# Loading b1 first, the weight in quarters, and C1 built quarter by quarter in a two-adapter residual kernel

### What does this kernel compute?

```python
def layer0(x, ids, weight, bias, A, Bw):          # A: [32, 16, 512], Bw: [32, 512, 16]
    h = einsum('bsd,brd->bsr', x, A[ids])
    return einsum('bsd,od->bso', x, weight) + bias + einsum('bsr,bor->bso', h, Bw[ids])

def layer1(x, A, B, ids):                          # A: [8, 512, 16], B: [8, 16, 512]
    Bx = einsum('bni,bri->bnr', x, B[ids])
    return einsum('bnr,bor->bno', Bx, A[ids]) * 1.0

x = x + layer0(x, itok_B_6_15, ...)
x = x + layer1(x, l1_A, l1_B, itok_B_3_7)
```

### What was edited?

Two warm-up products go from the start to a place behind `w_fill(0)`. SyncE issues `b1` first, then the weight in four quarters, then block 0 of `x`, `bw`, `a`, block 1 of `x`, `a1`, block 2, and behind them the ids and the bias, which ScalarE issued before. `a1` is spread over 128 partitions and zeroed first by VectorE; its copy by rank is split between GpSimd and ScalarE, and GpSimd makes its half behind the bias product. The chunks of the weight are laid out by VectorE for three quarters and by GpSimd for the last. C1 has one bank and is accumulated quarter by quarter. The first half of block 0's base product goes behind the turns of `bw` and of block 1, and the second half is split so that two chunks go without the down columns ahead of `wait_d(0)`.

```diff
-WARM_UPS = 8
+WARM_UPS = 6
+FILLERS = 2
...
-            load_w(0)
+            sp.dma_start(b1_rows[:, :], l1_b.rearrange("n r d -> (n r) d")).then_inc(b1_in, 16)
+            for oc in range(C):
+                sp.dma_start(w_rows[:, oc, :], w_view[:, oc, :]).then_inc(w_in[oc], 16)
             load_x(0)
-            load_w(1)
-            sp.dma_start(b1_rows[:, :], l1_b.rearrange("n r d -> (n r) d")).then_inc(b1_in, 16)
             sp.dma_start(bw_rows[:, :, :], lora_b.rearrange("n (c p) r -> (n c) p r", p=P)).then_inc(bw_in, 16)
-            sp.dma_start(a1_rows[:, :, :], l1_a.rearrange("n (c p) r -> (n c) p r", p=P)).then_inc(a1_in, 16)
+            sp.dma_start(a_rows[:, :, :], lora_a.rearrange("(g n) r d -> (n r) g d", g=C)).then_inc(a_in, 16)
             load_x(1)
-            sp.dma_start(a_rows[:, :, :], lora_a.rearrange("(g n) r d -> (n r) g d", g=C)).then_inc(a_in, 16)
+            sp.wait_ge(a1_zeroed, 1)
+            sp.dma_start(a1_rows[bass.ds(0, N1 * C, step=P // (N1 * C)), :, :],
+                         l1_a.rearrange("n (c p) r -> (n c) p r", p=P)).then_inc(a1_in, 16)
             load_x(2)
+            for layer, ids_of in ((L0, ids0), (L1, ids1)):
+                sp.dma_start(ids_all[:, layer, :, :]...).then_inc(ids_all_in, 16)
+            sp.dma_start(bias_all[:, :], ...).then_inc(bias_in, 16)
...
-            sp.wait_ge(a1_by_rank_ready, 1)
+            sp.wait_ge(a1_by_rank_ready, 2)
...
@@ gpsimd
-            pool.wait_ge(a1_in, 16)
-            nc.gpsimd.tensor_copy(a1_by_rank[:, :, :], a1_rows[:, :, :].rearrange("p o r -> p r o")).then_inc(a1_by_rank_ready, 1)
             pool.wait_ge(bias_in, 16)
             pool.wait_ge(b1_in, 16)
             nc.gpsimd.tensor_tensor(out=bias_b1_terms[:, :], in0=b1_rows[:, :], in1=bias_all[:, :],
                                     op=ALU.mult).then_inc(bias_b1_step, 1)
+            pool.wait_ge(a1_in, 16)
+            nc.gpsimd.tensor_copy(a1_by_rank[:, R // 2:R, :],
+                                  a1_rows[:, :, R // 2:R].rearrange("p o r -> p r o")).then_inc(a1_by_rank_ready, 1)
...
@@ tensor
+            def down(k, chunks):
+                half, at = U_AT[k % 2]
+                for c in chunks:
+                    for x_part, d_part in HALVES:
+                        nc.tensor.matmul(bank_of(k, half)[:, at:at + P], xt[:, k % 2, c, x_part, :],
+                                         wd[:, d_part, c, D_AT[k % 2]:D_AT[k % 2] + P],
+                                         start=False, stop=True, skip_group_check=True)
...
-            for oc in (0, 1):
-                w_fill(oc)
-            x_fill(0)
-            for oc in (2, 3):
-                w_fill(oc)
             ... (b1 is turned first)
-            wait_x(0)
-            wait_drained(pe, "w1")
-            base(0, range(C), halves=[0])
+            w_fill(0)
+            keep_warm(FILLERS)
             wait_drained(pe, "b1")
-            pe.wait_ge(w_chunked, C)
-            c1_chunk(0)
-            c1_chunk(1)
+            c1_part(0)
+            w_fill(1)
+            w_fill(2)
+            c1_part(1)
+            w_fill(3)
+            c1_part(2)
+            x_fill(0)
+            c1_part(3)
             pe.wait_ge(bw_in, 16)
             ... (turns of bw)
             x_fill(1)
+            wait_x(0)
+            wait_drained(pe, "w1")
+            base(0, range(C), halves=[0])
+
             wait_drained(pe, "w3")
-            c1_chunk(2)
-            c1_chunk(3)
             wait_drained(pe, "bw3")
             ... (G, turns of a)
             base(1, range(C), halves=[1])
             x_fill(2)
+            wait_drained(pe, "c1")
+            base(0, [0, 1], halves=[1], with_d=False, group_check=False)
+            wait_d(0)
+            down(0, [0, 1])
+            base(0, [2, 3], halves=[1], group_check=False)
             wait_drained(pe, "a3")
-            wait_d(0)
-            base(0, range(C), halves=[1])
             wait_d(1)
             base(1, range(C), halves=[0])
...
@@ scalar
             xt_high(1)
-            c1_high(1)
-            wait_drained(act, "c1_1")
+            act.wait_ge(a1_in, 16)
+            copy(a1_by_rank[:, 0:R // 2, :], a1_rows[:, :, 0:R // 2].rearrange("p o r -> p r o")).then_inc(a1_by_rank_ready, 1)
+            wait_drained(act, "c1")
             select(0, L1, first[0, L1])
...
@@ vector
             nc.vector.memset(warm[:, :], 0.0).then_inc(warm_ready, 1)
+            nc.vector.memset(a1_rows[:, :, :], 0.0).then_inc(a1_zeroed, 1)
```

More of the change, by code:

```diff
@@ L56, in two_lora_layers @@
         bw_rows = sb("bw_rows", [P, P, R])
-        a1_rows = sb("a1_rows", [N1 * C, P, R])
+        a1_rows = sb("a1_rows", [P, P, R])
         b1_rows = sb("b1_rows", [P, D])
@@ L75, in two_lora_layers @@
         bw_by_rank = sb("bw_by_rank", [P, R, P])
-        a1_by_rank = sb("a1_by_rank", [N1 * C, R, P])
+        a1_by_rank = sb("a1_by_rank", [P, R, P])
         row_ends = sb("row_ends", [P, GROUPS, ROW - D])
@@ L124, in two_lora_layers @@
         ids_in, ids_all_in, a_in, bw_in = sem("ids_in"), sem("ids_all_in"), sem("a_in"), sem("bw_in")
-        w_in = [sem("w_in_first"), sem("w_in_second")]
+        w_in = [sem(f"w_in_{oc}") for oc in range(C)]
         a1_in, b1_in, bias_in = sem("a1_in"), sem("b1_in"), sem("bias_in")
@@ L135, in two_lora_layers @@
         rows_step, rows_ready, warm_ready = sem("rows_step"), sem("rows_ready"), sem("warm_ready")
+        a1_zeroed = sem("a1_zeroed")
         filled, act_drained, dve_drained = sem("filled"), sem("act_drained"), sem("dve_drained")
-        w_plus, w_chunked, ids_f_ready = sem("w_plus"), sem("w_chunked"), sem("ids_f_ready")
+        w_plus, ids_f_ready = sem("w_plus"), sem("ids_f_ready")
+        w_chunked = [sem(f"w_chunked_{oc}") for oc in range(C)]
         bias_b1_step, bias_b1_ready = sem("bias_b1_step"), sem("bias_b1_ready")
@@ L147, in two_lora_layers @@
         y_ready = sem("y_ready")
-        FILL_BANK = {"w0": 1, "w1": 2, "w2": 5, "w3": 6, "b1": 0, "c1_0": 4, "bw0": 0, "bw1": 1, "bw2": 2,
-                     "bw3": 5, "c1_1": 6, "g": 0, "a0": 1, "a1": 2, "a2": 5, "a3": 4}
+        FILL_BANK = {"b1": 0, "w0": 1, "w1": 2, "w2": 5, "w3": 6, "c1": 4, "bw0": 0, "bw1": 1, "bw2": 2,
+                     "bw3": 5, "g": 6, "a0": 1, "a1": 2, "a2": 5, "a3": 0}
         FILLS = list(FILL_BANK)
-        ACT_DRAINS = ["w0", "w1", "w2", "w3", "c1_0", "c1_1", "g", "a0", "a1", "a2", "a3"]
-        DVE_DRAINS = ["w0", "w1", "b1", "w2", "w3", "bw0", "bw1", "bw2", "bw3", "c1_0", "c1_1",
-                      "a0", "a1", "a2", "a3"]
+        ACT_DRAINS = ["w0", "w1", "w2", "w3", "c1", "g", "a0", "a1", "a2", "a3"]
+        DVE_DRAINS = ["b1", "w0", "w1", "w2", "w3", "bw0", "bw1", "bw2", "bw3", "c1", "a0", "a1", "a2", "a3"]
         def fill_of(name):
@@ L177, in store_by_rank @@
             view = by_rank_dram[row:row + n * R, c * P:(c + 1) * P].rearrange("(n r) o -> n r o", r=R)
-            queue.dma_start(view, by_rank_part[bass.ds(c, n, step=C), :, :]).then_inc(table_stored, 16)
+            step = P // n
+            queue.dma_start(view, by_rank_part[bass.ds(c * step // C, n, step=step), :, :]).then_inc(table_stored, 16)
         block = ctx.enter_context(nc.Block())
@@ L193, in _ @@
             w_view = weight.rearrange("(c p) d -> p c d", p=P)
-            def load_w(half):
-                oc = slice(half * C // 2, (half + 1) * C // 2)
-                sp.dma_start(w_rows[:, oc, :], w_view[:, oc, :]).then_inc(w_in[half], 16)
-            load_w(0)
+            sp.dma_start(b1_rows[:, :], l1_b.rearrange("n r d -> (n r) d")).then_inc(b1_in, 16)
+            for oc in range(C):
+                sp.dma_start(w_rows[:, oc, :], w_view[:, oc, :]).then_inc(w_in[oc], 16)
             load_x(0)
-            load_w(1)
-            sp.dma_start(b1_rows[:, :], l1_b.rearrange("n r d -> (n r) d")).then_inc(b1_in, 16)
             sp.dma_start(bw_rows[:, :, :], lora_b.rearrange("n (c p) r -> (n c) p r", p=P)).then_inc(bw_in, 16)
-            sp.dma_start(a1_rows[:, :, :], l1_a.rearrange("n (c p) r -> (n c) p r", p=P)).then_inc(a1_in, 16)
+            sp.dma_start(a_rows[:, :, :], lora_a.rearrange("(g n) r d -> (n r) g d", g=C)).then_inc(a_in, 16)
             load_x(1)
-            sp.dma_start(a_rows[:, :, :], lora_a.rearrange("(g n) r d -> (n r) g d", g=C)).then_inc(a_in, 16)
+            sp.wait_ge(a1_zeroed, 1)
+            sp.dma_start(a1_rows[bass.ds(0, N1 * C, step=P // (N1 * C)), :, :],
+                         l1_a.rearrange("n (c p) r -> (n c) p r", p=P)).then_inc(a1_in, 16)
             load_x(2)
+            for layer, ids_of in ((L0, ids0), (L1, ids1)):
+                sp.dma_start(ids_all[:, layer, :, :].rearrange("p k b -> p (k b)"),
+                             ids_of.rearrange("(a k) -> a k", a=1).to_broadcast([P, B])).then_inc(ids_all_in, 16)
+            sp.dma_start(bias_all[:, :], bias.rearrange("(a n) -> a n", a=1).to_broadcast([P, D])).then_inc(bias_in, 16)
             sp.wait_ge(bw_by_rank_ready, 2)
```

(71 more changed lines are left out.)

### What did one profiled run look like?

How to read it: one execution, slowest core, us unless ns; L and a number is a source line. 1 busy time by engine, 2 the same in 40 slices (tenths; PEclk the granted TensorE clock), 3 DMA queues, 4 the chain that set the end, 5 groups by cost and what they waited for, 6 DMA issues and landing times.

```text
span 98.7 us, 2292 instructions
## 1 busy us (share of the span) xinstructions
PE 90.6 (92%) x656; PEld 89.1 (90%) x656; DVE 62.4 (63%) x118; ACT 56.9 (58%) x189; POOL 62.0 (63%) x128
## 2 busy tenths in 40 slices
PE   5963899999599999999999999999999999999980
PEld 5953799999499998999999999999999999999970
DVE  0105979745408637787876859587775958686360
ACT  3160356269529877694947748494856749490210
POOL 6683009982076799999695958567595957718500
PEclk9999999999999999999999999999999999999999
DMA  2999999965788257999999289995537182620205
GB/s 21 363 339 383 207 342 309 268 187 164 189 214 258 92 137 223 236 323 235 214 256 264 106 230 243 230 238 211 100 144 201 46 234 45 203 106 0 106 0 212
DMA packets 16304, 19.45 MB, mean 197 GB/s; under 512 B 1413, under 2 KB 11525, under 8 KB 16133
## 3 DMA queue, kind: packets, MB, share of 16 engines
q1 hardware_dynamic: 14576, 13.71, 48.1%
q0 software_dynamic: 1280, 5.28, 21.1%
q10 hardware_dynamic: 436, 0.33, 1.0%
HBM read 13.47 MB, written 5.84 MB: 196 GB/s over the span
## 4 chain that ended last, share of the span: by engine, by line
PE 82%; DMA 7%; DVE 4%; ACT 2%; issue 2%; SPq 1%; DVEq 0%; ACTq 0%
PE psum L384 55%; PE psum L421 11%; DMA w_rows<-in_L_cond_base_weight 7%; PE psum L413 4%; PE psum L461 4%; PE psum L368 4%; DVE table_rounded L628 3%; PE psum L451 2%; PE psum L361 1%; DVE y L667 1%; ACT row_ends L536 1%; ACT table_rounded L536 1%; ACT wd L536 0%; PE psum L395 0%; SPq L187 0%
## 5 line engine op out<-in xcount | busy, mean ns | idle before, releaser
L384 PE MATMUL psum<-wd,xt 128*128 128x256 f32 (+1 forms) x384 | 62.3, 311 | 1.5 <-ACT wd L536 1.1
L384 PEld LDWEIGHTS psum<-wd,xt 128*128 128x128 f32 x384 | 56.4, 188 | 1.9 <-issue 1.9
L536 ACT ACTIVATE wd<-table_rounded 128x128 fp32r x128 | 27.6, 297 | 15.5 <-PE psum L384 13.2
L333 POOL TENSOR_TENSOR up_rows<-gathered_rows,up_rows 128x512 fp32r<-128x512 f32 x16 | 20.6, 1289 | 14.8 <-ACT up_rows L536 14.8
L316 POOL DMA_INDIRECT gathered_rows<-by_rank,rows x16 | 15.9, 993 | 6.6 <-DMA by_rank<-row_ends 4.0
L628 DVE TENSOR_TENSOR xt<-psum,xt 128x512 fp32r<-128x512 f32 x16 | 11.0, 690 | 6.4 <-ACT xt L536 6.4
L635 DVE STREAM_TRANSPOSE psum<-x_squares 128x512 f32<-128x512 f32 x13 | 14.4, 1107 | 0.0
L421 PE MATMUL psum<-up_rows,u_sel 128*128 128x256 f32 x96 | 14.3, 285 | 0.0
L421 PEld LDWEIGHTS psum<-up_rows,u_sel 128*128 128x128 f32 x96 | 12.8, 190 | 0.2
L647 DVE STREAM_TRANSPOSE psum<-psum 128x128 f32<-128x128 f32 x16 | 5.3, 330 | 11.7 <-PE psum L384 11.6
L326 POOL TENSOR_TENSOR g_sel<-gathered_rows,batch_mask 128x16 f32<-128x16 f32 x64 | 12.1, 228 | 0.8 <-DMA gathered_rows<-by_rank,rows 0.6
(11 more groups left out here) (56 smaller groups left out, 68.6 us busy)
## 6 DMA issues: line engine op xcount, KB each, us to landing
out<-y SPq DMA_DIRECT2D x15, 256.0 KB
x_squares<-in_x SPq DMA_DIRECT2D x8, 256.0 KB, 6.4
w_rows<-in_L_cond_base_weight SPq DMA_DIRECT2D x2, 512.0 KB, 5.1
bw_rows<-in_L_cond_lora_B_w SPq DMA_DIRECT2D x1, 1024.0 KB, 10.7
a_rows<-in_L_cond_lora_A_w SPq DMA_DIRECT2D x1, 1024.0 KB, 14.7
by_rank<-bw_by_rank SPq DMA_DIRECT2D x4, 256.0 KB
x_squares<-in_x SPq DMA_DIRECT2D x8, 128.0 KB, 3.2
x_rows<-in_x SPq DMA_DIRECT2D x3, 256.0 KB, 11.5
```

Source lines behind the costliest of these rows:

```text
L333: nc.gpsimd.tensor_tensor(out=up_rows[:, k % 2, LO, :], in0=gathered_rows[:, k % GATHERS, 0:D], in1=up_rows[:, k % 2, HI, :], op=ALU.subtr ...
L384: last = nc.tensor.matmul(bank_of(k, half)[:, start:end], xt[:, k % 2, c, x_part, :], wd[:, w_part, c, col:col + end - start], start=(c == ...
L536: return nc.scalar.activation(dst, src, ACT.Copy)
```

### How fast was the old version?

| | before |
|---|---|
| median of 3 runs | 99.7 us (99.51 to 99.75) |
| the profiled execution's own time | 100.56 us |
| its span in the profile | 98.7 us |
| TensorE busy | 90.6 us (92%) |
| VectorE, ScalarE, GpSimd busy | 62.4, 56.9, 62.0 us |
| chain that ended last | PE 82%, DMA 7%, DVE 4%, ACT 2% |
| TensorE's longest waits in the set-up | 2.5 us (until 8.93), 0.4 us (until 10.97), 1.1 us (until 27.06) |
| granted TensorE clock | full throughout |

### What was expected?

TensorE was taken to bound the kernel, busy for 90.6 of 98.7 us. Half a microsecond from its late set-up plus half from the late gather made 1.0 us over 99.7: 100.7 us, range 98.6 to 102.0.

### What happened to the run time?

Run time went up by 0.65%.

| | before | after |
|---|---|---|
| median | 99.75 us (99.32 to 100.74, 20 runs) | 100.59 us (99.85 to 102.61, 20 runs) |
| ratio | | 1.0065 (1.0034 to 1.0096): slower |
| the profiled execution's own time | 100.56 us | 100.96 us |
| its span | 98.7 us | 98.8 us |
| TensorE busy in the span | 90.6 us | 92.2 us |

A forecast was written before the change was run, and what follows sets the result against it.

The forecast's parts named there:

- both terms of the sum: In the set-up: TensorE net half a microsecond late, and the late gather adding another half microsecond.
- the landing of block 1 of x: In the set-up's loads: block 1, now behind a, lands at 17.3 us and TensorE waits there about 2 us.
- G ends near 23.1: TensorE in the set-up: after waiting for block 1 it needs 0.5 + 1.7 + 3.6 us, ending G near 23.1 instead of 22.1.
- TensorE's own path: TensorE's set-up work, held by block 1 of x: net half a microsecond late.
- The split of block 0's half product: At TensorE's wait for the selected down columns: splitting this product gives back about 0.5 us.
- The second path: GpSimd's bias product and half a1 copy, then stores (near 22.7) and gather (near 29): 2 us later, adding half a microsecond.
- Its slack of about 1 us: On the path from the a1 copy to the first gather: about 1 us of the 2 us delay costs nothing.
- The sum, 0.5 + 0.5: Half a microsecond from TensorE plus half from the late gather: 1.0 us slower, against 99.7.
- The strongest way to the other side: Set-up: block 1 lands by 16 us, gathers stay within slack, filled gap gains about 1.2 us: 98.5 us; chance of faster 0.32.
- The fillers bring nothing: TensorE in the set-up: the granted clock stayed full through the old gap, so filler products gain nothing.
- the old gap: TensorE's 2.5 us idle time before the second weight half, which the change fills with C1's quarters.

### Why was the prediction right in its time and wrong in its steps?

The main cause of the outcome: the change made TensorE 1.4 to 3.0 us earlier in the set-up, but put GpSimd's half of the a1 copy behind the bias product, and the bias lands last. The copy feeds the stores by rank, the row ends, the gathers and the first product of g. TensorE therefore waited 1.9 us there in one profile and 2.6 us in another, and the whole lead was gone. With these two GpSimd instructions swapped, and nothing else, the kernel took 98.65 us, where the change took 101.05 beside it (100.59 over 20 runs) and the kernel before 99.78. The kernel before with its bias product put ahead of its a1 copy took 103.91 us. A gain of 1.3% was in the change, and the later path took it back and a little more.

The kernel before stands here twice, as it was profiled (100.56 us) and in an execution nearer to its median, with six semaphores more that nothing uses (99.64 us):

| us in the span | before | before, 2nd | change, 1st profile | change, 2nd | change, a1 copy first |
|---|---|---|---|---|---|
| bias product starts | 18.81 | 18.02 | 16.52 | 17.64 | 17.37 |
| GpSimd's a1 copy starts | 14.92 | 13.44 | 17.73 | 18.85 | 15.13 |
| stores by rank of a1 | 19.42 | 17.24 | 19.71 | 20.83 | 17.86 |
| first gather | 26.92 | 25.82 | 26.64 | 27.77 | 25.14 |
| TensorE's wait before the product of g | 0 | 0 | 1.9 | 2.6 | 0 |
| first product of g | 32.79 | 31.86 | 31.85 | 33.06 | 30.61 |
| from there to the end of the span | 65.9 | 65.9 | 66.95 | 65.8 | 65.9 |

The last row closes the account. Behind the first product of g the four executions at full clock take the same 65.8 to 65.9 us, so the start of that product sets the span. Only the first profile of the change has 1.0 us more, and there the granted clock stood at 0.57 between 32 and 36 us.

The +0.65% adds up from two parts. Among runs without a clock fall the span's median is 98.2 us with the change and 97.9 without it, 0.3 us: against the kernel before as it usually runs, the gathered rows are that much later than TensorE was. The time minus the span is 2.13 us against 1.84, another 0.3 us. The second part showed in every kernel with the changed set-up and in none with the old one; six idle semaphores in the old kernel did not bring it. What it is stays open. The 8 of the 20 runs with a clock fall have a median span of 99.5 us, and are likely the rest of the 0.84 us between the medians.

Point by point:

- The time, 100.7 us forecast and 100.59 measured, was met by luck: both terms of the sum were wrong, their errors cancel, and about half of the measured loss is 0.3 us outside the span, which was not in the sum.
- The step that failed first was the landing of block 1 of x. It was put at 17.3 us, from the 3.7 us between two landings in the old kernel, and a two-microsecond wait of TensorE with it. It landed at 13.8 us, and TensorE had no wait there in the first profile and 0.8 us in the second. Of the 3.5 us, 1.4 stood in the execution that the forecast was read from: block 1 landed there at 15.2 us, but at 13.8 in the other execution of the kernel before. The rest is that the bytes moved faster: 370 to 384 GB/s from 8 to 12 us in four profiles with the changed set-up, against 287 to 317 in four with the old one. Part of this is probably the ids and bias loads leaving ScalarE's queue: with them moved alone in the old kernel, bw landed 3.8 us behind the weight in one profile, instead of 4.3 to 4.9 in three. The rest was not separated. The Trainium skill ("DMA: Bandwidth & Descriptors", Queues, rings and completion order) says that SyncE's and ScalarE's queues feed the same 16 engines and are served in turn, packet by packet; that profile agrees, since the loads issued 6 to 7 us later on the other queue seem to have held up one that was already under way.
- So "G ends near 23.1" was wrong by 3.5 us: it ended at 19.6, and at 20.2 in the second profile. TensorE's own path did not come half a microsecond late: it was ready for the first product of g at 30.0 and 30.5 us, 2.5 to 3.0 us earlier than in the profile before and 1.5 to 2.1 us earlier than in the other execution.
- The split of block 0's half product worked as described: the wait for the selection fell from 1.1 to 0.2 us.
- The second path was the right one to name, and its mechanism is the one that the runs bear out. Its size was off, for the same reason: the bias was put at 19.5 us and landed at 16.4 to 17.6, the stores at 22.7 and began at 19.7 to 20.8, the gather near 29 and came at 26.6 to 27.8, which is 0.3 us earlier to 1.9 us later than in the two executions of the kernel before. The forecast also made the stores 3.3 us late and the gather only 2, without a reason; with stores at 22.7 the trace before gives a gather near 29.8 (2.96 us for the stores and 4.1 from the store of the row ends to the gather). Its slack of about 1 us was nearly right: 0.8 us by the old kernel with the bias product first.
- The sum, 0.5 + 0.5, holds only as a join of the two paths: rows 2 us late with 1 us of slack are 1 us late, half a microsecond more than TensorE. TensorE and the gathered rows do join at the first product of g, where the later one decides. With TensorE early instead of late, its term should have been nothing and not 0.5, as a lead of one path buys nothing there. With the measured sizes TensorE would be ready at 30.0 to 30.5 and the rows are at 31.9 to 33.1, where the product started at 31.9 and 32.8 in the two executions of the kernel before. That is the near tie that was measured in the span.
- The strongest way to the other side was forecast as 98.5 us, with block 1 landing early and the gathers' delay inside its slack. Block 1 did land by 16 us, the gathers' delay did not stay inside its slack. With GpSimd's two instructions swapped it did, and the kernel took 98.65 us.
- "The fillers bring nothing" was judged from the old gap alone, where the clock had stayed full. It was not tested for the two fillers of the change. The change made a new wait, and the clock fell in 9 of 24 runs, in the profiled one right behind that wait. With fillers in that wait none of 10 runs had a fall, but at 100.64 us they made the kernel no faster.

### What carries over to other kernels?

When a change speeds up the engine that bounds a stage, look for the place where that engine next meets another path, and date both there: the later one decides, and a lead of the other is worth nothing. Put work whose result goes out to DRAM and comes back through a gather ahead of work that waits for the last load, on every engine that does both. Before trusting a landing time worked out from bytes ahead in a queue, ask what else was loading at the time, and how far the profiled execution lies from the median: here it lay 0.8 us above, with the loads on which the forecast rested a microsecond and more late.

### What did the runs show of the hardware?

- The bytes ahead in a queue are a poor guide to landing times when large loads overlap. In the changed kernel a, block 1, a1 and block 2 were issued from 4.08 to 5.88 us and each landed 9.1 to 9.3 us after its issue, 1 MB and 256 KB alike. They did land in the order of their issue.
- The same share of the DMA engines' time can move different amounts: from 8 to 12 us the engines were busy all the time (a share of 1.02 and 1.00) in the profiles before and after, and moved 287 and 373 GB/s.
- TensorE's clock has two levels in these records. After 1.9 us without work the granted clock was 0.50 from 33 to 35 us, the 1.2 GHz level, and six base products took 1.92 us instead of 1.05; yet after a 2.6 us wait in another execution it stayed at 1.00. The Trainium skill ("TensorE: Matmul & The Clock Gate", What's actually happening) describes a clock that follows how busy TensorE has been recently, and says that what the same kernel sees of it varies from run to run; the 9 of 24 runs agree. The kernel before, with no such wait, had a fall in 5 of 26 runs (mean clock 0.983), so that wait is not its only occasion.
- Two kernels with nearly the same span can differ by 0.3 us in time: 1.84 us outside the span with the old set-up, 2.13 us with the new one. Nearly all runs lie within 0.1 us of these; a few of the old set-up reached 2.0.
